# First attention's first unit: another order of scores, products, exponentials and a mask

**Profile.** How to read it: one execution, slowest core, us unless ns; L and a number is a source line. 1 busy time by engine, 2 the same in 40 slices (tenths; PEclk the granted TensorE clock), 3 DMA queues, 4 the chain that set the end, 5 groups by cost and what they waited for, 6 DMA issues and landing times.

```text
span 155.6 us, 2762 instructions; the slowest of 8 cores (154.0 to 155.6 us)
## 1 busy us (share of the span) xinstructions
PE 138.6 (89%) x957; PEld 86.0 (55%) x957; DVE 106.9 (69%) x292; ACT 92.3 (59%) x221; POOL 55.4 (36%) x103
## 2 busy tenths in 40 slices
PE   6699979999999798899999986999998999889880
PEld 2264757677665464464555754676875646355320
DVE  5699876747757346668699689587997413865582
ACT  7353785769846834361575874379876784345330
POOL 7224255566627830501039952332260500130000
PEclk9999999999999999999999999699999999999998
DMA  5820000000000000000000000000000000000101
GB/s 58 252 93 0 0 4 0 2 2 6 0 0 0 4 0 0 0 4 0 0 0 2 0 0 0 4 0 0 6 0 0 4 0 0 0 0 0 40 0 34
DMA packets 1822, 2.01 MB, mean 13 GB/s; under 512 B 144, under 2 KB 1424, under 8 KB 1808
## 3 DMA queue, kind: packets, MB, share of 16 engines
q1 hardware_dynamic: 1808, 1.83, 4.6%
HBM read 1.57 MB, written 0.26 MB: 12 GB/s over the span
## 4 chain that ended last, share of the span: by engine, by line
PE 61%; DVE 20%; ACT 10%; issue 4%; POOL 2%; DVEq 0%; POOLq 0%
PE ps L419 8%; PE ps L228 7%; PE ps L368 7%; DVE rmax L576 5%; PE ps L400 5%; PE ps L381 5%; ACT probs L501 3%; PE ps L743 2%; PE ps L397 2%; PE ps L773 2%; PE ps L787 2%; PE ps L779 2%; PE ps L337 2%; POOL rstd L262 2%; ACT h L821 2%
## 5 line engine op out<-in xcount | busy, mean ns | idle before, releaser
L576 DVE TENSOR_REDUCE rmax<-ps 128x2 f32<-128x512 f32 (+1 forms) x56 | 36.4, 685 | 9.5 <-PE ps L372 4.5
L501 ACT ACTIVATE probs<-ps 128x384 f32<-128x384 f32 (+1 forms) x64 | 33.3, 542 | 16.1 <-PE ps L400 8.1
L228 PE MATMUL ps<-zeros_h 128*128 128x512 bf16 x101 | 29.9, 399 | 1.4 <-POOL zeros_h L159 1.4
L653 POOL TENSOR_TENSOR km<-qk,const_in 96x512 fp32r<-96x512 f32 (+1 forms) x14 | 17.5, 1250 | 34.9 <-DVE qk L557 22.8
L368 PE MATMUL ps<-km,qk 96*128 96x512 f32 x56 | 23.3, 461 | 2.2 <-POOL km L653 1.2
L419 PE MATMUL ps<-probs,vx 128*32 128x256 f32 (+1 forms) x256 | 19.0, 373 | 1.1 <-DVE probs L592 1.1
L262 POOL TENSOR_TENSOR rstd<-veps,minus_half 128x2 f32<-128x2 f32 x8 | 5.7, 713 | 35.5 <-DVE veps L257 35.3
L400 PE MATMUL ps<-qk,km 128*128 128x256 f32 x64 | 13.4, 306 | 0.7 <-ACT probs L501 0.7
L368 PEld LDWEIGHTS ps<-km,qk 96*128 96x128 f32 x56 | 10.3, 195 | 6.3 <-issue 5.0
L662 POOL TENSOR_SCALAR_AFFINE_SELECT probs<-probs 128x256 f32<-128x256 f32 x30 | 11.4, 405 | 6.5 <-ACT probs L501 6.4
L228 PEld LDWEIGHTS ps<-zeros_h 128*128 128x128 bf16 x101 | 8.5, 104 | 8.9 <-issue 4.0
(11 more groups left out here) (145 smaller groups left out, 259.3 us busy)
## 6 DMA issues: line engine op xcount, KB each, us to landing
wf_in<-weights_f SPq DMA_DIRECT2D x1, 436.0 KB, 5.9
wb_in<-weights_b SPq DMA_DIRECT2D x1, 389.0 KB, 6.4
X<-x_in SPq DMA_DIRECT2D x2, 128.0 KB, 3.6
wa_in<-weights_a SPq DMA_DIRECT2D x1, 256.0 KB, 4.4
y_out<-X SPq DMA_DIRECT2D x2, 128.0 KB, 2.0
causal_in<-causal SPq DMA_DIRECT2D x1, 128.0 KB, 4.7
const_in<-const SPq DMA_DIRECT2D x1, 66.5 KB, 3.3
```

The costliest lines, as they stand in the source:

```text
L228: nc.tensor.matmul(S["ps"][0:rows, bank, :], S["zeros_h"][:, 0:rows], S["zeros_h"][:], start=True, stop=True)
L501: act.activation(probs[:, u % 2, i, 0:cols], ST[i % 2][:, 0:cols], ACT.Exp, scale=scale).then_inc(S["ex"], 1)
L576: dve.reduce_max(rmax[:, u % 2, t, heads], MX[n % 3][:, 0:cols].rearrange("p (i k) -> p i k", k=keys), AX).then_inc(S["red"], 1)
L653: pool.tensor_tensor(km[0:SL, g, 0:n, :], qk[0:SL, g, 1, :].bitcast(F32).unsqueeze(1).broadcast_to([SL, n, T]), S["const"]["head_rows"][0: ...
```

**Starting point.**

| what | value |
|---|---|
| median of 3 runs | 157.32 us (157.21 to 157.7) |
| time of the profiled execution | 157.28 us |
| its span, slowest core | 155.6 us |
| spans of the 8 cores | 154.0 to 155.6 us |
| granted TensorE clock, mean of a core | 0.982 to 0.993 |
| TensorE matmuls busy | 138.6 us (89%) |
| VectorE busy | 106.9 us (69%) |
| ScalarE busy | 92.3 us (59%) |
| GpSimd busy | 55.4 us (36%) |

**Reference program.**

```python
x = x + attention_a(layernorm(x))        # causal, 16 heads of 8, T = 256, D = 128
x = x + ffn(layernorm(x))                # three cycles of a gated coupling
x = x + attention_b(layernorm(x) * gamma + beta)   # not causal, with biases
x = x + ffn(layernorm(x))

# inside either attention
q, k, v = split(x @ w_qkv)
att = softmax(mask(q @ k.T / sqrt(8)))   # per head
y = (att @ v) @ w_out
```

**Modification.** On TensorE the first unit gets a function of its own. The second unit's last piece of scores for maxima comes directly behind the turned maxima of the first; the first two scores come ahead of the third unit's queries and keys; of six filler matmuls two are left. On ScalarE the first unit's first two exponentials both come ahead of the third unit's high parts, and the fourth unit's mask moves from the end of the first unit to behind the second exponential of the second. The second attention's order stays as it was.

```diff
@@ first_maxima
             att.turn_max(B, 0)
-            att.make_qk(B, 2, banks[2])
-            if p == 0:
-                att.scores_for_max(B, 1, 2)
+            att.scores_for_max(B, 1, 2)
+
+        def ramp_unit():
+            att.scores(0, 0, 0)
+            att.scores(0, 0, 1)
+            att.make_qk(0, 2)
+            att.turn_x(1)
+            att.scores(0, 0, 2)
+            att.turn_max(0, 1)
+            busy(6, 1)
+            att.make_qk(0, 3)
+            att.scores(0, 0, 3)
+            busy(6, 1)
+            for j in range(3):
+                att.scores_for_max(0, 2, j)
@@ order of the first attention on TensorE
         first_maxima(0)
-        unit(0, 0)
+        ramp_unit()
         second_unit(0)
@@ unit(p, u) on ScalarE
             att.exponentials(B, g, 0)
-            if u == 0:
-                high_parts(*n2)
             if u == 2:
                 att.mask_k_act(*before)
             att.exponentials(B, g, 1)
             if u == 0:
+                high_parts(*n2)
+            if u == 0:
                 att.copy_xh(B + 1)
                 att.mask_k_act(*n2)
+            if u == 1:
+                att.mask_k_act(*n2)
             if p and u == 1:
-                att.mask_k_act(*n2)
                 att.copy_xh(B + 1)
...
             att.exponentials(B, g, 3)
-            if u == 0:
-                att.mask_k_act(*inside)
```

**Outcome.** New time over old: 1.0062, so slower.

The changed kernel took 158.41 us (median of 20 runs, 157.58 to 159.72), the kernel before 157.40 us beside it. The ratio is 1.0062 with a 95% interval of 1.0043 to 1.008: slower, and outside the forecast range. A few runs were slow (one die over 1% longer than the other at a lower clock, or a time over 1.5% above the same kernel's fastest), and all ratios and counts of runs leave them out.

The account below looks back on a forecast made before the run. No engine is full in this stretch; a ring of short steps between TensorE, ScalarE and VectorE sets its end. With the wait moved and TensorE about 0.2 us later, the forecast was 157.5 us, range 156.8 to 158.0.

Parts of the forecast that it names:

- The third unit's high parts get no earlier, by the two exponentials ahead of them, and cost 0.1: Third unit: high parts start near 17.55 us against 17.47, fourth unit's products about 19.1 against 19.01; no gain, 0.1 lost.
- TensorE's wait of 0.94 us for an exponential is moved, not removed: Fourth unit: the exponential no longer stands behind the mask, but the next matmul, first scores for maxima, needs that mask.
- the strongest argument for a faster kernel: Mask's scores do not end last; the removed 0.94 less 0.3 reaches the end: 156.7 us; faster by over 0.3%: 0.19.
- The size of this delay, 0.2 us: Fourth unit's first scores for maxima start near 23.75 us against 23.54, making TensorE about 0.2 us later.
- the sum: Fourth unit's scores for maxima: exponentials at about 21.9 us, plus 0.84, mask 0.91, release about 0.1: near 23.75.
- the release of the scores by the mask: From the fourth unit's mask to its first scores for maxima: about 0.1 us.
- one filler fewer: Ahead of the second unit's two exponentials: 0.59/2 = 0.3 us gained, less the 0.1 lost at the high parts.
- TensorE is 0.2 us later and nothing else happens; idle time is only idle time: Behind the fourth unit's scores TensorE's order is unchanged, about 0.2 us later; fillers removed elsewhere only become idle time.

**Why the forecast was wrong.**

The main cause of the slower time (158.41 against 157.40 us) is where the change puts the fourth unit's mask. Behind two exponentials it starts 7.14 us after the row of maxima (which ScalarE writes beside the first unit's queries) instead of 6.25, and TensorE waits 0.87 us for it ahead of that unit's first scores for maxima. Two things follow. From the start of that row to the first product with the values a core takes 9.87 us instead of 9.43, 0.44 us more. And the clock granted to TensorE falls to 0.50 near 25 us on some cores, which puts a core 1.50 us back.

With the mask alone moved in the kernel before, the delay was 0.54 us, the clock fell near 25 us on two of eight cores, and 11 of 12 runs had a core with a mean clock below 0.978, against 22 of 55 of the kernel before on that chip (the ratio, 1.0029, interval 0.9995 to 1.0063, is by itself not clear of noise). With the mask alone put back in the changed kernel no core fell near 25 us and the ratio was 1.002 (0.9987 to 1.0053), but 0.34 of the 0.44 us stayed: a filler ahead of the third unit's scores for maxima makes a delay of its own. With the mask put back and that filler set behind the first of these scores, the delay was 0.13 us and the ratio 0.9993 (0.9961 to 1.0025).

Step by step:

- **The third unit's high parts get no earlier, by the two exponentials ahead of them, and cost 0.1.** Right: they start 0.13 us later, and the fourth unit's products 0.14.
- **TensorE's wait of 0.94 us for an exponential is moved, not removed.** Right: it became 0.35 us ahead of the third score and 0.87 ahead of the scores for maxima. So the gain that the strongest argument for a faster kernel counted on never reached the end.
- **The size of this delay, 0.2 us.** Too small by nearly half: the fourth unit's scores for maxima came 0.37 us later. The second unit's exponentials started 6.38 us behind the row of maxima where the sum had 6.28, and from there to the scores it took 1.91 us instead of 1.85. Of this the release of the scores by the mask, put at about 0.1, was 0.25 us (mask from 22.67 to 23.57, matmul at 23.82), while the mask began 0.76 us behind the exponentials' start where the sum had 0.84. After the wait that matmul took 0.47 us instead of 0.40, and at the first product with the values the delay was 0.44.
- **What hid the second delay.** Putting the mask back alone left 0.34 us: the filler ahead of the third unit's scores for maxima, and the late products, hold up VectorE, whose low parts release the mask. The two run side by side, so undoing the mask alone gave back only 0.10 us. With the mask late and the first unit's last two fillers left out the delay was 0.20: the fillers are a good part of the 0.44. The sum counted one filler fewer as a gain of 0.3 us, and not that the one left now stands ahead of the third unit's scores.
- **TensorE is 0.2 us later and nothing else happens; idle time is only idle time.** This step failed. The sum put the granted clock at nothing. The delay of 0.44 us by itself gives 157.84 us, inside the forecast range of 156.8 to 158.0; what it leaves out is that with the wait at its new place TensorE's clock falls to 0.50 near 25 us on some cores, 1.50 us on a core it hits. The fall was on 9 of 32 profiled cores of the kernels with the mask behind the exponentials and the wait open, on none of 16 with that wait filled, and on none of 32 with the mask early, before included. The number of fillers in the first unit did not decide it: with four taken out of the kernel before, no core fell near 25 us. Each profile is one run of eight cores.
- **How the fall reaches the time.** The time is that of the slowest of eight cores, and the fall near 25 us sets it through cores that fall a second time: of the nine, four fall near 97 us too and are below 0.978 in mean clock, while the other five have the early fall in place of the late one and end at 155.6 to 156.3 us, not as the slowest. The mean clocks in the record of every run point the same way. On one chip 11 of 12 runs with the mask alone moved had a core below 0.978, 9 of 23 with the wait filled, 15 of 34 with the mask early and 22 of 55 of the kernel before; on the other 12 of 16 with the mask late and the wait open against 1 of 15 of the kernel before.

How much of the lost 1.0 us each part makes is only half settled. In the 8 of the 20 runs without a core below 0.978 mean clock the changed kernel took 157.98 us; in the other 12, 158.81. The first is 0.58 above the kernel before, most of it the delay of 0.44, and inside the forecast range. The second needs a core with two falls, and when the changed kernel was run again all six runs of the changed kernel had such a core, with 158.76 against 157.47 us. But filling the wait with three fillers, which cleared the falls near 25 us from the profile and made runs with a core below 0.978 fewer, left ratios of 1.0043 and 1.0042, with intervals that reach from 1.0008 to 1.0077: a gain by the clock isn't shown in the median times. Falls near 57 us, seen on one core each of three profiled runs, the kernel before with fewer fillers among them, also bring a core's mean clock below 0.978 together with the one near 97; their cause stays open.

**What to carry to other kernels.**

When an operation is moved back to free one wait, ask who else waits for it: the instruction right behind the freed one may need it too, and the wait then only changes its place. Undo each of two suspected delays alone and both together, since with delays that run side by side, undoing one alone gives back little. In a kernel that lasts as long as its slowest core, look at every core's granted clock over the whole span before adding up instruction times, and at where TensorE idles, not only at how long.

**What was not expected of the hardware.**

It was not the longest wait of TensorE that was followed by falls of its clock. A single wait of 1.36 us ahead of the third score was followed by no fall near 25 us on eight cores; waits of 0.35 and 0.87 us, the second ending at 24.41 on a core whose clock fell at about 25.3, were followed by one on 9 of 32. What it is about the two waits that brings the fall is not shown. Three fillers in the second wait, 0.82 us of matmuls on zeros, took the time from the row of maxima to the first product with the values from 9.87 to 9.89 us, so they cost nothing there, and in the two kernels that had them no core of 16 fell near 25 us. Nor did the early fall always make a core later at the end: the five cores that had it in place of the one near 97 us ended at 155.6 to 156.3 us, the four with both at 156.4 to 157.3.

The Trainium skill, page "TensorE: Matmul & The Clock Gate", section "What's actually happening", names two states of the clock, 1.2 GHz when idle and 2.4 GHz when busy. The traces agree on the two levels: on the core that fell, the granted clock was 1.00 until 25.2 us, 0.50 from 26 to 28 and 1.00 again from 28.8. The level is not that of the moment, though: from 26 to 27 us TensorE was busy all the time at 0.50. Why some cores fall and others, with the same order of work, do not, no run here shows.
